# Second layer's opening reordered, and four kinds of layer-0 work moved to other steps

## The diff under test

Layer 0: the turned attention outputs (`pe_oT`) go from the end of a TensorE step to right after its scores, and their split (`dve_oT`) from the start of DVE's next step to the end of the same step, behind the masks; the low parts of the turned tokens (`dve_xT`) come one step later; of the statistics `n2` (second tile) goes from step 14 to 15, `n3` (second tile) from 0 to 2, `n4` (second tile) from 8 to 9, with the POOL and ACT work that follows them. Layer 1: in `first()` the projection of the next keys and values goes between the second and the third scores, `n2` of the second tile goes behind the second mask, and the tail's norms, sums and applications are put between other instructions. No arithmetic is added or left out.

```diff
@@ -326,6 +326,9 @@
     def finishing(b):
 
         return 0 <= b < NB - 1
+
+    def n4_steps(b):
+        return (4, 8) if b == NB else (4, 9)
 
     def oT_before(i):
 
@@ -484,27 +487,28 @@
         b, s = divmod(i, PAIRS)
         if i >= 3 and i % 2 == 1 and i // 2 <= GROUPS:
             pool_max(pl, i // 2 - 1)
-        if finishing(b - 2) and s == 1:
+        if finishing(b - 2) and s == 0:
+            ln2.inverse(pl, (b - 2) * BT + 1, minus_half)
+        if finishing(b - 2) and s == 3:
             ln3.inverse(pl, (b - 2) * BT + 1, minus_half)
         if within(b + 2) and s in (4, 8):
             ln1.inverse(pl, (b + 2) * BT + (s - 4) // 4, minus_half)
-        if finishing(b - 2) and s in (5, 9):
-            ln4.inverse(pl, (b - 2) * BT + (s - 5) // 4, minus_half)
+        if finishing(b - 2) and s - 1 in n4_steps(b):
+            ln4.inverse(pl, (b - 2) * BT + n4_steps(b).index(s - 1), minus_half)
         if finishing(b - 1) and s == 13:
             ln2.inverse(pl, (b - 1) * BT, minus_half)
         if finishing(b - 1) and s == 15:
-            ln2.inverse(pl, (b - 1) * BT + 1, minus_half)
             ln3.inverse(pl, (b - 1) * BT, minus_half)
         if finishing(b - 1) and s == 14:
             pool_add(pl, b - 1, 0, ln2, x1_done)
-        if finishing(b - 2) and s == 0:
+        if finishing(b - 2) and s == 1:
             pool_add(pl, b - 2, 1, ln2, x1_done)
         if 0 <= i - LT - 1 < STEPS:
             pool_prob_lo(pl, i - LT - 1)
         if i >= LV + 2 and (i - LV) % 2 == 0 and (i - LV) // 2 <= GROUPS:
             pool_normalise(pl, (i - LV) // 2 - 1)
-        if finishing(b - 2) and s in (6, 10):
-            pool_add(pl, b - 2, (s - 6) // 4, ln4, x2_done)
+        if finishing(b - 2) and s - 2 in n4_steps(b):
+            pool_add(pl, b - 2, n4_steps(b).index(s - 2), ln4, x2_done)
         if within(b + 1) and s == 9:
             pool_v(pl, b + 1)
         if within(b + 1) and s in (10, 11):
@@ -679,14 +683,16 @@
             act_wf_hi(act, s // 2)
         if 0 <= p < STEPS:
             act_prob_hi(act, p)
-        if finishing(b - 2) and s == 1:
+        if finishing(b - 2) and s == 0:
+            act_a2(act, b - 2, 1)
+        if finishing(b - 2) and s == 3:
             act_a3(act, b - 2, 1)
-        if finishing(b - 2) and s in (5, 9):
-            act_a4(act, b - 2, (s - 5) // 4)
-        if within(b + 2) and s in (10, 11):
-            act_a1(act, b + 2, s - 10)
-        if finishing(b - 1) and s in (13, 15):
-            act_a2(act, b - 1, (s - 13) // 2)
+        if finishing(b - 2) and s - 1 in n4_steps(b):
+            act_a4(act, b - 2, n4_steps(b).index(s - 1))
+        if within(b + 2) and s in (11, 12):
+            act_a1(act, b + 2, s - 11)
+        if finishing(b - 1) and s == 13:
+            act_a2(act, b - 1, 0)
         if finishing(b - 1) and s == 15:
             act_a3(act, b - 1, 0)
         ahead["scalar_late"](act, b, s)
@@ -849,12 +855,8 @@
             dve_o(dve, (i - LV) // 2 - 1)
         if finishing(b - 2) and s == 1:
             dve_x1T(dve, b - 2, 0)
-        if within(b + 1) and s == 2:
-            dve_xT(dve, b + 1, 0, E1)
-        if within(b - 1) and s in (2, 6, 10):
-            dve_oT(dve, b - 1, (s + 2) // 4)
-        if within(b + 1) and s == 4:
-            dve_xT(dve, b + 1, 1, E1)
+        if within(b + 1) and s in (3, 5):
+            dve_xT(dve, b + 1, (s - 3) // 2, E1)
         if finishing(b - 2) and s == 5:
             dve_x1T(dve, b - 2, 1)
         if within(b + 1) and s == 6:
@@ -864,8 +866,6 @@
             dve_k_lo(dve, b + 1)
         if within(b + 1) and s in (9, 10):
             dve_q(dve, b + 1, s - 9)
-        if within(b) and s == 14:
-            dve_oT(dve, b, 0)
         if within(b + 1) and s == 15:
             dve_q(dve, b + 1, 2)
         if within(b) and s == 0:
@@ -881,6 +881,10 @@
             dve_mask(dve, i, 1)
         if splits:
             dve_max(dve, i // 2 - 1)
+        if within(b - 1) and s in (1, 5, 9):
+            dve_oT(dve, b - 1, (s + 3) // 4)
+        if within(b) and s == 13:
+            dve_oT(dve, b, 0)
         if norm is not None:
             norm.moments(dve, n)
         if finishing(b - 1) and s == 14:
@@ -893,7 +897,7 @@
 
     def dve_stats(dve, b, s):
 
-        if finishing(b - 2) and s == 0:
+        if finishing(b - 2) and s == 2:
             dve_n3(dve, b - 2, 1)
             return ln3, (b - 2) * BT + 1
         if within(b + 2) and s in (3, 7):
@@ -902,12 +906,12 @@
                 dve.wait_ge(x_in[2], 16 * (NB - 2))
             ln1.stats(dve, (b + 2) * BT + t, xrow(b + 2, t))
             return ln1, (b + 2) * BT + t
-        if finishing(b - 2) and s in (4, 8):
-            t = (s - 4) // 4
+        if finishing(b - 2) and s in n4_steps(b):
+            t = n4_steps(b).index(s)
             dve_n4(dve, b - 2, t)
             return ln4, (b - 2) * BT + t
-        if finishing(b - 1) and s in (12, 14):
-            t = (s - 12) // 2
+        if finishing(b - 1) and s in (12, 15):
+            t = (s - 12) // 3
             dve_n2(dve, b - 1, t)
             return ln2, (b - 1) * BT + t
         return ahead["stats"](dve, b, s)
@@ -1078,6 +1082,10 @@
             pe_late(pe, p, 0)
         if i < STEPS:
             pe_scores(pe, i, 1)
+        if within(b - 1) and s in (1, 5, 9):
+            pe_oT(pe, b - 1, (s + 3) // 4, i)
+        if within(b) and s == 13:
+            pe_oT(pe, b, 0, i)
         if i >= 2 and i % 2 == 0 and i // 2 <= GROUPS:
             pe_max(pe, i // 2 - 1, i)
         if 0 <= p < STEPS:
@@ -1088,10 +1096,6 @@
 
     def pe_beside(pe, i, b, s):
 
-        if within(b - 1) and s in (1, 5, 9):
-            pe_oT(pe, b - 1, (s + 3) // 4, i)
-        if within(b) and s == 13:
-            pe_oT(pe, b, 0, i)
         if within(b + 1) and s == 7:
             pe.wait_ge(nm_split, 3 * ((i - 1) // 2))
             if oT_before(i):
@@ -1597,10 +1601,12 @@
         tail["pe_wo"](pe)
 
         def first():
-            for h in range(HG):
-                scores(pe, 0, 0, h)
+            scores(pe, 0, 0, 0)
+            scores(pe, 0, 0, 1)
             pe.wait_ge(l0["oT_out"], 2 * NB * KD)
             project_kv(pe, 1, 1)
+            scores(pe, 0, 0, 2)
+            scores(pe, 0, 0, 3)
             pe.wait_ge(l0["o_sum"], l0["pairs"])
             stream.turn(pe, 0, 2 * BT, BO)
             pe.wait_ge(l0["wo_out"], NT - 1)
@@ -1772,8 +1778,8 @@
             act_qw(act, 0, 1, 0, 2)
         if b == NB and s == 0:
             act_qw(act, 0, 1, 2, 4)
-        if b == NB - 1 and s in (4, 8, 12, 14):
-            stream.pre_apply(act, 0, (4, 8, 12, 14).index(s))
+        if b == NB - 1 and s in (4, 8, 13, 15):
+            stream.pre_apply(act, 0, (4, 8, 13, 15).index(s))
 
     def scalar(act, ffn_opening):
         act_kv(act, 0, 0)
@@ -1790,19 +1796,21 @@
 
         def first():
             act_exp(act, 0, 0, 0)
+            tail["act_a2"](act, 0)
             act_exp(act, 0, 0, 1)
-            both(lambda t: tail["act_a2"](act, t))
             act_exp(act, 0, 0, 2)
+            tail["act_a2"](act, 1)
             act_exp(act, 0, 0, 3)
+            act_kv(act, 1, 1)
             stream.hi(act, 0, 2 * BT, BO)
             stream.hi(act, 0, 2 * BT + 1, BM[1])
-            act_kv(act, 1, 1)
             act_k_hi(act, 1, 1)
+            tail["act_a3"](act, 0)
             act_q(act, 1, 1, 0)
             act_pT(act, 0, 0, 0)
             act_pT(act, 0, 0, 1)
+            tail["act_a3"](act, 1)
             act_q_hi(act, 1, 1, 0)
-            both(lambda t: tail["act_a3"](act, t))
             act_q(act, 1, 1, 1)
             both(lambda t: tail["act_x1T"](act, t))
             act_q_hi(act, 1, 1, 1)
@@ -1971,8 +1979,8 @@
             dve_part(dve, slice(0, QC), 1, kvw_hi, 1, kvw_lo)
         if b == NB and s in (3, 4):
             stream.lo(dve, 0, s - 1, BS[s - 3])
-        if b == NB and s in (2, 5):
-            p = (s - 2) // 3
+        if b == NB and s in (2, 7):
+            p = (s - 2) // 5
             dve_part(dve, q_columns(p), p + 2, qw_hi, p + 1, qw_lo)
 
     def stats_ahead(dve, b, s):
@@ -1997,18 +2005,21 @@
         dve_q_add(dve, 0, 0, 1)
         tail["dve_n2"](dve, 0)
         dve_q_lo(dve, 0, 0, 1)
-        tail["dve_n2"](dve, 1)
 
         def first():
-            for h in range(HG):
-                dve_mask(dve, 0, 0, h)
+            dve_mask(dve, 0, 0, 0)
+            dve_mask(dve, 0, 0, 1)
+            tail["dve_n2"](dve, 1)
+            dve_mask(dve, 0, 0, 2)
+            dve_mask(dve, 0, 0, 3)
             dve_inverse(dve, 0, 0, 0)
+            tail["dve_n3"](dve, 0)
+            dve_inverse(dve, 0, 0, 1)
+            dve_k_cos(dve, 1, 1)
             stream.lo(dve, 0, 2 * BT, BO)
-            dve_inverse(dve, 0, 0, 1)
             stream.lo(dve, 0, 2 * BT + 1, BM[1])
-            dve_k_cos(dve, 1, 1)
             dve_k_add(dve, 1, 1)
-            both(lambda t: tail["dve_n3"](dve, t))
+            tail["dve_n3"](dve, 1)
```

(8 more changed lines are left out.)

## The computation

```python
x = x + _layernorm(_L0_attn_ref(_layernorm(x), Wq, Wkv, Wo))        # 32 heads of 16, one kv head, ALiBi, causal
x = x + _layernorm(_L0_ffn_ref(_layernorm(x), W, bias, A, Bf, coeffs, scales))  # one 512x512 linear with adapters
x = x + _layernorm(_L1_attn_ref(_layernorm(x), Wq, Wk, Wv, Wo))     # 32 heads of 128, 8 kv heads, rotary, causal
x = x + _layernorm(_L1_ffn_ref(_layernorm(x), W_gate, W_up, W_down))  # silu(gate) * up, then down, F = 1376
return x

def _layernorm(x, axis=-1, eps=1e-05):
    m = jnp.mean(x, axis=axis, keepdims=True)
    v = jnp.var(x, axis=axis, keepdims=True)
    return (x - m) / jnp.sqrt(v + eps)
```

## Baseline

| What | before |
|---|---|
| time, median of 3 runs | 1155.91 us (1155.31 to 1157.02) |
| the profiled execution's own time | 1158.52 us |
| its span | 1156.7 us |
| PE busy | 1073.0 us (93%) |
| DVE, ACT, POOL busy | 716.7, 644.4, 640.6 us |
| PE busy in 0 to 240 us (layer 0's steps, start included) | 189.99 us |
| PE busy in 260 to 280 and 280 to 300 us (layer 1's opening) | 16.29 and 16.51 us |
| granted PE clock there | 0.89 and 0.77 of full |
| idle of PE before the x1T turn at 294.06 us, ended by ACT's `x_tok` (`act_a3`) | 3.49 us |

### Its profile

The page is one execution under the profiler, slowest core; times in us unless marked ns, Lnnn a source line. Parts: engine busy times, 40 slices in busy tenths (PEclk is TensorE's granted clock), DMA queues, the critical chain, the costliest instruction groups (busy, mean ns, idle before and its releaser), DMA issues. The chain is left out here.

```text
span 1156.7 us, 23007 instructions
## 1 busy us (share of the span) xinstructions
PE 1073.0 (93%) x7400; PEld 934.1 (81%) x7400; DVE 716.7 (62%) x2246; ACT 644.4 (56%) x1504; POOL 640.6 (55%) x774
## 2 busy tenths in 40 slices
PE   4879798778899999999999999999999998999995
PEld 3557575568789999999999999999999976888884
DVE  4878787855466566665666666566665774443345
ACT  3578677846565656656565675666666554111112
POOL 2589798954545544634544453563455664644445
PEclk9899898978899999999999999999999998999998
DMA  7322131110101001101101110110110001101101
GB/s 231 96 78 85 47 96 57 30 55 1 37 1 56 24 15 56 36 0 54 36 0 54 36 50 4 36 54 0 36 54 1 1 1 55 55 28 54 54 1 73
DMA packets 28233, 50.38 MB, mean 44 GB/s; under 512 B 4211, under 2 KB 15361, under 8 KB 27267
## 3 DMA queue, kind: packets, MB, share of 16 engines
q1 hardware_dynamic: 27552, 49.26, 13.0%
q10 hardware_dynamic: 614, 0.29, 0.1%
HBM read 44.10 MB, written 5.24 MB: 43 GB/s over the span
## 5 line engine op out<-in xcount | busy, mean ns | idle before, releaser
L200 PE MATMUL bank<-XT_hi,w_hi 128*128 128x256 f32 x768 | 219.6, 286 | 0.0
L202 PE MATMUL bank<-XT_hi,w_lo 128*128 128x256 f32 x768 | 217.3, 283 | 0.0
L201 PE MATMUL bank<-XT_lo,w_hi 128*128 128x256 f32 x768 | 216.1, 281 | 0.0
L1745 ACT ACTIVATE prob<-prob,neg_max 128x128 f32<-128x128 f32 (+1 forms) x256 | 113.3, 445 | 59.8 <-DVE neg_max L1932 59.8
L200 PEld LDWEIGHTS bank<-XT_hi,w_hi 128*128 128x128 f32 x768 | 145.8, 190 | 0.0
L201 PEld LDWEIGHTS bank<-XT_lo,w_hi 128*128 128x128 f32 x768 | 145.6, 190 | 0.0
L202 PEld LDWEIGHTS bank<-XT_hi,w_lo 128*128 128x128 f32 x768 | 145.4, 189 | 0.0
L2125 POOL TENSOR_SCALAR prob<-prob,row_inv 128x128 f32<-128x128 f32 (+1 forms) x256 | 136.8, 553 | 1.0 <-DVE row_inv L1940 1.0
L2117 POOL TENSOR_TENSOR q_rot<-q_rot,sin 128x512 f32<-128x512 f32 x64 | 82.7, 1292 | 81.2 <-ACT q_rot L1712 81.2
L458 POOL TENSOR_TENSOR prob_lo<-prob,prob_hi 128x768 f16<-128x768 f32 x64 | 105.4, 1651 | 15.7 <-ACT prob_hi L615 15.7
L200 PE MATMUL bank<-wo_hi,oT_hi 128*128 128x512 f32 x256 | 106.4, 416 | 2.8 <-DVE q_sum L1908 2.1
(11 more groups left out here) (197 smaller groups left out, 3231.4 us busy)
## 6 DMA issues: line engine op xcount, KB each, us to landing
ffn_raw<-in_ffn_w_dram SPq DMA_DIRECT2D x11, 768.0 KB, 4.3
wo_raw<-in_wo_dram SPq DMA_DIRECT2D x8, 1024.0 KB, 4.8
w_raw<-in_w_dram SPq DMA_DIRECT2D x7, 1024.0 KB, 5.8
q_aug<-q_bounce SPq DMA_DIRECT2D x48, 128.0 KB, 2.7
w_raw<-in_w_dram SPq DMA_DIRECT2D x7, 512.0 KB, 4.0
q_bounce<-q_stage SPq DMA_DIRECT2D x16, 192.0 KB, 2.5
out_dram<-X SPq DMA_DIRECT2D x8, 256.0 KB, 2.0
X<-in_x_dram SPq DMA_DIRECT2D x3, 512.0 KB, 5.6
```

Of the source, the lines that this page charges most:

```text
L200: pe.matmul(out, lh, rh, start=first, stop=False)
L201: pe.matmul(out, lh, rl, start=False, stop=False)
L202: return pe.matmul(out, ll, rh, start=False, stop=last)
L1745: act.activation(prob[:, h, c0:c1], prob[:, h, c0:c1], ACT.Exp, bias=neg_max[:, h, qb:qb + 1], scale=-1.0, accum_out=row_sum[:, h, qb:qb + ...
```

## Measured

Faster: a run takes 1.3% less time than it did.

| What | before | after |
|---|---|---|
| time, median | 1156.38 us (1155.31 to 1157.02, 4 runs) | 1140.88 us (1136.96 to 1147.69, 4 runs) |
| ratio to before | | 0.9869, 95% interval 0.9836 to 0.9902 |
| span of the profiled execution | 1156.7 us | 1145.9 us |
| mean granted PE clock of the four executions | 0.964 (the profiled one) | 0.969, 0.977, 0.980, 0.980 |
| start of layer 1's first scores | 270.81 us | 266.54 us |

The median of before is 0.5 us above the one given earlier, since a fourth execution (1156.86 us) has been added. The kernel became 15.5 us faster by the medians. The profiled execution of after is the slowest of its four (1147.69 us, clock 0.969); the three others took 1136.96 to 1141.8 us at 0.977 to 0.980. So the two traces show 10.8 us of the gain: 4.3 us up to layer 1's first scores, 5.6 us in the opening, 0.9 us behind it.

A forecast was written before the change was run, and what follows sets the result against it. TensorE was taken to bound the kernel from layer 1 on; about 5.5 us from layer 1's opening and net 1.5 us from layer 0 sum to 7 us, giving 1149 us, range 1144 to 1154 us.

The forecast's parts named there:

- The first hole goes: Layer 1's opening: TensorE's 3.7 us wait before the third scores is filled with the next keys and values, wholly removed.
- The clock behind it stays up: Layer 1's opening, behind the first hole: the slow stretch of some 5.5 us at clock 0.50 gives back another 2.7 us.
- The second hole, ahead of the x1T turns, stays, about 1 us longer: Layer 1's opening, 290 to 294 us: the wait for the second tile's a3 stays, about 1 us longer.
- The second hole's low clock stays: Layer 1's opening, behind the second hole: the slow stretch at clock 0.50 stays; no gain counted.
- The opening's forecast of 5.5 us: Layer 1's opening: 6.4 us from the first hole and its clock, with the second hole about 1 us longer.
- Layer 0 nets 1.5 us: Layer 0: a tenth of TensorE's waits for masks returned, some 2 us, part lost to waits for POOL; net 1.5 us.
- The strongest way to the other side: Layer 0 waits for POOL and x1T, clock falls more often, opening's second hole grows: 1160 us; chance of slower 0.08.

## Looking back

### Why the prediction was too small

The kernel took 15.5 us less, where 7 us had been forecast. The main cause: TensorE stands less, in layer 1's opening and in layer 0's steps, and with that its clock lies less often at the lower of its two levels; both places give about as much. With layer 1's reordered opening alone the kernel took 1148.36 us against 1158.97 us (10.0 us less by the ratio), with layer 0's part alone 1146.24 us (9.4 us less), with the whole change beside them 1143.04 us (16.7 us less). The traces show less waiting and higher clock together; no run changes one without the other. How much of it is clock: in the traced run with layer 0's part alone, 11.9 us were gone before layer 1's first scores, 4.6 us of them idle and 7.3 us shorter busy time for the same matmuls, at a granted clock of 0.94 instead of 0.90. In the traced run of the reordered opening alone, 8.5 us were gone, 3.0 us idle and 5.5 us busy, clock 1.00 instead of 0.81.

The Trainium skill's page "TensorE: Matmul & The Clock Gate", section "HAM oscillation — how this bites in real kernels", reckons the cost of low clock as half of the time spent at it. By that rule the traced execution with layer 0's part alone (mean clock 0.974 over 1145.4 us) would have 11.9 us less busy time than that of before (0.964 over 1156.7 us): an estimate, half of the difference between 59.6 and 83.3 us at half speed. Measured were 6.8 us (1066.2 against 1073.0 us busy), so the rule gives more than was measured here. Part of the low-clock time lies in waits, as over 290 to 294 us of before, where the clock was 0.83 and TensorE busy 0.57 of 4 us; whether that is the whole difference is not shown.

**The first hole goes: right.** The 3.7 us that TensorE stood ahead of layer 1's third scores had come from n2, the statistics of the last batch's second tile, standing ahead of the masks on VectorE. With the next keys and values projected between the scores and n2 behind the second mask, the stretch is full.

**The clock behind it stays up: right.** Where it had been 0.50 over 276 to 280 us, it is 1.00. With these two moves alone the opening took 30.3 us instead of 35.4 and the kernel 4.5 us less (2.4 to 6.5); forecast for them were 6.4 us, less about 1 us for a longer second hole.

**The second hole, ahead of the x1T turns, stays, about 1 us longer: wrong.** It was read as a wait for a3 of the second tile, forecast to come perhaps 5 us sooner. It ended with a3 of the first tile (293.12 us plus 0.80; the turn started at 294.06). Both stood in ACT's order behind `q_hi`, for which ACT waited 2.69 us, and this queue was not in the forecast. Counted from layer 1's first scores a3 of the first tile came 9.7 us sooner in the trace of the whole change (279.20 less 266.54 against 293.12 less 270.81), so that its turn could go ahead, and a3 of the second 7.5 us sooner (282.02 less 266.54 against 293.82 less 270.81): 0.68 and 2.20 us of waiting instead of 3.49 us. With the first two moves alone, a3 still behind `q_hi` and ACT waiting 2.70 us for it, the hole did grow, to 4.97 us, as the forecast had it. No run moves a3 alone.

**The second hole's low clock stays: right for the whole change, by luck.** In both traces of it the clock was at 0.50 behind the hole, over 284 to 290 us at least. With the reordered opening alone, the same waits (0.70 and 2.20 us, then 1.26 us) cost no clock at all. The opening's forecast of 5.5 us was met almost exactly by the trace of the whole (5.6 us), but by two errors that cancel: it was made of 2.7 us less idle and 2.7 us of clock, and the trace has 4.3 us less idle and 1.3 us less busy time. The reordered opening alone missed it (8.5 us in its trace, 10.0 us timed).

**Layer 0 nets 1.5 us: the step that failed.** Layer 0's part alone took 9.4 us off the kernel. The forecast took a tenth of the 27.1 us of waits for masks as the gain, less something for POOL. Masks were waited for 13.2 us less (12.3 and 1.6 instead of 18.4 and 8.7 us, in the trace of the whole change), half of the waits and not a tenth. What came back was in kind as forecast and more: 3.4 us for POOL's outputs `o_tok`, and 3.8 us for the maxima's DMA and 2.1 us for the token low parts, which had not been thought of; a 5.0 us wait for `o_inv` became 3.2 us for POOL's `prob_lo` and 1.2 us for `o_inv`. Net idle fell by 5.7 us in that trace. Above all the sum had no term for the clock in layer 0, though it had one in the opening: the windows of before, 0.74 in 180 to 200 us and 0.69 in 220 to 240 us, had shown as much low clock in layer 0 as in the opening. The run with layer 0's part alone shows that term: 7.3 us of busy time in its trace, and little in the three of nine executions with a mean clock of 0.966, which took 1155.1 to 1156.5 us. In the trace of the whole change, one of its slowest executions, the term is missing: busy time in layer 0 rose by 1.4 us. Its faster executions have no trace, only their mean clock of 0.977 to 0.980.

**The range, 1144 to 1154 us: too narrow for this.** The same program took 1136.96 us at clock 0.980 and 1147.69 us at 0.969. This change, which moves TensorE's short waits around, put about 10 us at stake that no sum of waits shows.

**The strongest way to the other side, earlier turns waiting for POOL and a growing second hole, 1160 us: did not come.** Its mechanism was there (waits for `o_tok` went from 0.9 to 4.3 us, for `prob_lo` from none to 3.2 us), but the masks gave back twice the 6.6 us. The other part, that the later n3 would hold up x1T in layer 0, did not come: the wait of 1.5 us that stood there before is gone.

What stays open: why the clock stays up, in most executions, with layer 0's two halves together and with neither alone (the turned outputs alone 2.2 us, the later statistics and low parts alone 0.2 us, 9.4 us together; the halves ran on another chip, where before itself was 2.2 us faster and the two together were not run), and why equal waits in the opening cost clock in one kernel and not in the other. No run here separates this from where each stretch happens to fall.

### What to carry to other kernels

Where TensorE alternates between short waits and work, read the granted clock window by window beside the idle time, and give it a term of its own. Here 3.0 us less waiting came with 5.5 us less busy time in one trace, 4.6 with 7.3 us in another, and 5.7 us with none in a third. Compare busy time for the same instruction count to tell the two apart. When TensorE waits for a bank that a mask has to free, put into the gap work that needs neither, and take from in front of the mask all that waits for somebody else. Ask the same of every queue that ends a wait: a3 was late here because of what stood ahead of it on ACT. Then look at the next hole, since the first one's gain may otherwise flow into it (3.49 us became 4.97 us here when only the first was closed).

### What the runs showed of the hardware

One program gave two clusters of times on one chip, six executions at 1143.7 to 1147.2 us with a mean granted clock of 0.974 to 0.980, and three at 1155.1 to 1156.5 us with 0.966, with nothing between.

The clock fell without a long wait: in the trace of before it is 0.50 over 180 to 190 us, and the four waits of TensorE that came ahead of it and at its start, from 176 to 183 us, were 0.56, 0.68, 0.97 and 0.62 us. The windows, and the longest of the four:

```profile
176.00:180.00 4.00, 2.23 (x26) 1.33 (x24) 3.82 (x19) 3.84 (x9) 4.00 (x6) 1.00 0.02 4
180.00:190.00 10.00, 8.94 (x49) 5.96 (x50) 6.19 (x35) 4.75 (x9) 6.89 (x8) 0.50 0.29 86
...
180.44 0.29 PE L979 MATMUL bank<-k_aug,q_aug 115*128 115x128 bf16 x1 [0.97 <-DVE neg_max L781]
```

Ahead of that fall stood several short waits, not one hole; TensorE was busy 2.23 of the 4 us. And with the reordered opening alone waits of 0.70, 2.20 and 1.26 us, within 7.4 us, brought no fall.
